# A three-stage decoder layer on one core: half splits in every step, and turns of rows and heads placed in earlier steps

## What was changed

GpSimd's two halves of a split stand in two successive steps from step 2 on, and the moves stand two steps apart. Rows of cross-attention and later are taken one step sooner; a self-attention row u is turned at the end of step u+4 instead of in the middle of step u+5, into `ps_y` instead of `ps_x`. The heads' quotient of cross-attention is turned at the end of its own step, also into `ps_y`. Output products, logits, routing and experts stand one step sooner, and the last step is 46. VectorE normalises ahead of the second pair of maxima, and has three of GpSimd's rows.

```diff
--- before.py
+++ after.py
@@ -39,7 +39,7 @@
 
 PARTS = 4
 
-POOL_ROWS = range(B, U - GB)
+POOL_ROWS = range(B + 3, U - GB)
 
 RB = B // 2
 
@@ -61,59 +61,61 @@
     5: (("context_k", 1),),
     6: (("context_v", 1),),
     7: (("context_x", 2),),
-    9: (("cross_q", 0),),
+    8: (("cross_q", 0),),
     10: (("context_k", 2),),
     11: (("context_v", 2),),
-    13: (("cross_q", 1),),
+    12: (("cross_q", 1),),
     14: (("context_x", 3), ("offset", 0)),
     15: (("context_k", 3),),
-    17: (("cross_q", 2),),
+    16: (("cross_q", 2),),
     18: (("context_v", 3),),
-    21: (("y", 1), ("cross_q", 3)),
-    32: (("y", 12), ("expert", 0)),
-    33: (("expert", 2),),
-    34: (("expert", 4),),
-} | {t: (("y", t - 20),) for t in range(20, 32) if t != 21}
+    19: (("y", 0),),
+    20: (("y", 1), ("cross_q", 3)),
+    32: (("y", 13), ("expert", 2)),
+    33: (("y", 14), ("expert", 4)),
+    34: (("y", 15),),
+} | {t: (("y", t - 19),) for t in range(21, 32)}
 LATE = {
     -3: (("split_a", 4),),
     -2: (("move", 3), ("split_b", 4), ("add", 5)),
     -1: (("split_a", 5),),
     0: (("move", 4), ("split_b", 5)),
-    1: (("move", 5), ("add", 6), ("split_a", 6)),
-    2: (("split_b", 6), ("add", 7)),
-    3: (("split_a", 7),),
-    4: (("move", 6), ("split_b", 7)),
-    5: (("move", 7),),
-    6: (("split_a", 8), ("split_b", 8)),
-    8: (("move", 8),),
-    9: (("split_a", 9), ("split_b", 9)),
-    10: (("move", 9),),
-    11: (("split_a", 10), ("split_b", 10)),
-    12: (("move", 10), ("experts_in", 0)),
-    13: (("split_a", 11), ("split_b", 11)),
-    14: (("move", 11),),
-    15: (("split_a", 12), ("split_b", 12)),
-    16: (("move", 12),),
-    17: (("split_a", 13), ("split_b", 13)),
-    18: (("move", 13),),
-    19: (("split_a", 14), ("split_b", 14)),
-    20: (("move", 14),),
-    21: (("split_a", 15), ("split_b", 15)),
+    1: (("add", 6), ("add", 7)),
+    2: (("move", 5), ("split_a", 6)),
+    3: (("split_b", 6),),
+    4: (("move", 6), ("split_a", 7)),
+    5: (("split_b", 7),),
+    6: (("move", 7), ("split_a", 8)),
+    7: (("split_b", 8),),
+    8: (("move", 8), ("split_a", 9)),
+    9: (("split_b", 9),),
+    10: (("move", 9), ("split_a", 10)),
+    11: (("split_b", 10),),
+    12: (("move", 10), ("split_a", 11), ("experts_in", 0)),
+    13: (("split_b", 11),),
+    14: (("move", 11), ("split_a", 12)),
+    15: (("split_b", 12),),
+    16: (("move", 12), ("split_a", 13)),
+    17: (("split_b", 13),),
+    18: (("move", 13), ("split_a", 14)),
+    19: (("split_b", 14),),
+    20: (("move", 14), ("split_a", 15)),
+    21: (("split_b", 15),),
     22: (("move", 15),),
-    26: (("logits", 0),),
-    29: (("logits", 1), ("route_max", 0)),
-    30: (("route_first", 0),),
-    31: (("route_second", 0), ("route_gates", 0)),
-    32: (("y", 13), ("expert", 1)),
-    33: (("y", 14), ("logits", 2), ("expert", 3)),
-    34: (("y", 15), ("expert", 5)),
-    35: (("expert", 6),),
-    36: (("expert", 7),),
-    37: (("logits", 3), ("route_max", 1)),
-    38: (("route_first", 1),),
-    39: (("route_second", 1), ("route_gates", 1)),
-} | {32 + b: (("expert", b),) for b in range(8, B)}
-FIRST, LAST = -AHEAD, 32 + B - 1
+    25: (("logits", 0),),
+    28: (("logits", 1), ("route_max", 0)),
+    29: (("route_first", 0),),
+    30: (("route_second", 0), ("route_gates", 0)),
+    31: (("expert", 0), ("expert", 1)),
+    32: (("logits", 2), ("expert", 3)),
+    33: (("expert", 5),),
+    34: (("expert", 6),),
+    35: (("expert", 7),),
+    36: (("logits", 3), ("route_max", 1)),
+    37: (("route_first", 1),),
+    38: (("route_second", 1), ("route_gates", 1)),
+} | {31 + b: (("expert", b),) for b in range(8, B)}
+FIRST, LAST = -AHEAD, 31 + B - 1
 
 
 SINGLES = {"self_x": "act", "self_v": "act", "expert": "dve"}
@@ -346,10 +348,6 @@
             else:
                 read_pair(eng, kind, g)
 
-        def rows_before(t):
-
-            return sum(row_unit(s, 5) is not None for s in range(FIRST, t))
-
         def rows_of(eng, r):
 
             if r in POOL_ROWS:
@@ -357,12 +355,16 @@
             else:
                 eng.wait_ge(xh_done, NG + r + 1 - (len(POOL_ROWS) if r > POOL_ROWS[-1] else 0))
 
+        def self_row(t):
+
+            return t - 4 if 0 <= t - 4 < B else None
+
+        def cross_row(t):
+
+            return t - 5 if crossing(t - 5) else None
+
         def row_unit(t, late):
-
-            for u in (t - late, t - late - 1):
-                if live(u) and crossing(u) == (u == t - late - 1):
-                    return u
-            return None
+            return t - late if live(t - late) else None
 
         def move_terms(eng, n, k):
 
@@ -623,9 +625,8 @@
                 if live(u + AHEAD):
                     pe.wait_ge(shift_sb, u + AHEAD + 1)
                 need(pe, ot_sb, u)
-                need(pe, row_sb, rows_before(u + 2))
-                if crossing(u - 2):
-                    pe.wait_ge(att_sb, u - 2 - B + 1)
+                if cross_row(u + 1) is not None:
+                    pe.wait_ge(row_sb, cross_row(u + 1) + 1)
                 for a in range(2):
                     for s in range(2):
                         for j in range(4):
@@ -650,26 +651,22 @@
                     scores(t + AHEAD, 0)
                 if live(t):
                     shifted(t, 0)
-                r = row_unit(t, 5)
+                r = cross_row(t)
                 if r is not None:
                     rows_of(pe, r)
                     pe.wait_ge(ot_sb, min(t - 1, U))
                     need(pe, row_sb, r)
-                    if crossing(t - 4):
-                        pe.wait_ge(att_sb, t - 4 - B + 1)
                     pe.transpose(ps_x[:, 0:C], xh[r // GB % 2][:, r % GB, :], ident_s).then_inc(row_ps, 1)
-                u = t - 3
-                if crossing(u):
-                    pe.wait_ge(att_done, u + 1)
-                    pe.wait_ge(ot_sb, u + 2 if live(u + 1) else u + 1)
-                    pe.transpose(ps_x[:, 384:384 + N], att[u % 2][:, :, :].rearrange("n h d -> n (h d)"),
-                                 ident_s).then_inc(att_ps, 1)
                 if t >= 0:
                     turn_shift(t + AHEAD - 1)
                 u = t - 2
                 if live(u):
                     pe.wait_ge(ot_sb, u + 1)
                     need(pe, att_done, u)
+                    if self_row(t - 1) is not None:
+                        pe.wait_ge(row_sb, self_row(t - 1) + 1)
+                    if crossing(t - 3):
+                        pe.wait_ge(att_sb, t - 3 - B + 1)
                     for a in range(2):
                         last = pe.transpose(ps_y[:, N * a:N * a + N], ot[u % 2][:, a, :], ident_s)
                     last.then_inc(ot_ps, 1)
@@ -686,6 +683,17 @@
                     shifted(t, 1)
                 if live(t - 1):
                     weigh(t - 1)
+                u = t - 2
+                if crossing(u):
+                    pe.wait_ge(att_done, u + 1)
+                    pe.transpose(ps_y[:, 384:384 + N], att[u % 2][:, :, :].rearrange("n h d -> n (h d)"),
+                                 ident_s).then_inc(att_ps, 1)
+                r = self_row(t)
+                if r is not None:
+                    rows_of(pe, r)
+                    need(pe, row_sb, r)
+                    pe.wait_ge(att_done, t - 1)
+                    pe.transpose(ps_y[:, 256:256 + C], xh[r // GB % 2][:, r % GB, :], ident_s).then_inc(row_ps, 1)
                 for work in LATE.get(t, ()):
                     extra(*work)
 
@@ -802,7 +810,7 @@
                     into = cross_xt[r // GB % 2][:, N * (r % GB):N * (r % GB) + N]
                 else:
                     into = xt_all[:, r - B, :]
-                nc.scalar.copy(into, ps_x[:, 0:C]).then_inc(row_sb, 1)
+                nc.scalar.copy(into, ps_y[:, 256:256 + C] if r < B else ps_x[:, 0:C]).then_inc(row_sb, 1)
 
             def exponentials(u, half):
 
@@ -820,13 +828,7 @@
                     if u >= 3:
                         act.wait_ge(shift_in[(u - 3) % 4], 32 * ((u - 3) // 4 + 1))
                     nc.scalar.copy(shift_t[u % 3][:, :], ps_x[0:4 * HALF, 256:256 + N // 2].bitcast(BF16)).then_inc(shift_sb, 1)
-                u = t - 3
-                if crossing(u):
-                    act.wait_ge(att_ps, u - B + 1)
-                    if crossing(u - 2):
-                        act.wait_ge(pair_full, pair_at["y", u - 2 - B] + 1)
-                    nc.scalar.copy(att_t[u % 2][:, :], ps_x[:, 384:384 + N]).then_inc(att_sb, 1)
-                r = row_unit(t, 5)
+                r = cross_row(t)
                 if r is not None:
                     copy_row(r)
                 for work in MID.get(t, ()):
@@ -838,6 +840,15 @@
                     act.wait_ge(pv, u + 1)
                     need(act, ot_ps, u - 1)
                     nc.scalar.copy(ot[u % 2][:, :, :].rearrange("c r n -> c (r n)"), ps_x[:, 0:2 * N]).then_inc(ot_sb, 1)
+                r = self_row(t)
+                if r is not None:
```

(19 more changed lines are left out.)

## The program it belongs to

```python
# x, ctx: (16, 128, 128) float32; 16 heads of 8 channels
x = x + self_attention(layernorm(x), Wq, Wk, Wv)            # rotary q and k, softmax, no output product
x = x + cross_attention(layernorm(x), ctx, Wq, bq, Wk, bk, Wv, bv, Wo, bo)
h = layernorm(x)
probs = softmax(h @ router_w.T)                             # 8 experts, the best 2 are taken
vals, idx = top_k(probs, 2)
w = vals / (vals.sum(-1) + 1e-6)
x = x + sum over the 2: (h @ expert[idx] + probs[idx]) * w
```

## The kernel as it stood

| | before |
|---|---|
| median of 3 runs | 242.0 us |
| profiled execution | 241.32 us, span 239.4 us |
| TensorE (PE) busy | 192.0 us, 80% |
| VectorE (DVE) busy | 178.6 us, 75% |
| GpSimd (POOL) busy | 167.9 us, 70% |
| ScalarE (ACT) busy | 129.6 us, 54% |
| chain that ended last | PE 36%, POOL 22%, DVE 18%, issue 10%, SPq 5%, ACT 5% |

### Profiler output for the unedited kernel

One profiled execution on the slowest core, in us unless ns is written; L12 is line 12 of the kernel. 1 busy time (PEld: TensorE's weight loads), 2 busy tenths in 40 slices (PEclk: granted clock), 3 DMA queues, 4 the chain that ended last, 5 costly groups with the idle time before them and its releaser, 6 DMA issues.

```text
span 239.4 us, 7076 instructions
## 1 busy us (share of the span) xinstructions
PE 192.0 (80%) x2504; PEld 123.3 (51%) x2504; DVE 178.6 (75%) x477; ACT 129.6 (54%) x281; POOL 167.9 (70%) x345
## 2 busy tenths in 40 slices
PE   7497876879699687868759779599998898979790
PEld 2353436646467464746446556466776554343330
DVE  6799769657589797868866797589876685768872
ACT  2205100458487677657755776567785553550772
POOL 6676795838975849678695887967577455780795
PEclk9979998679999999999997999979997997985998
DMA  5564550343434250535513225130000000000011
GB/s 164 144 175 124 148 140 3 89 112 96 112 79 128 72 136 7 133 84 146 133 44 95 64 78 136 49 92 3 5 5 4 4 0 22 22 25 22 8 39 45
DMA packets 23081, 17.87 MB, mean 75 GB/s; under 512 B 3485, under 2 KB 22534, under 8 KB 23046
## 3 DMA queue, kind: packets, MB, share of 16 engines
q1 hardware_dynamic: 22518, 17.15, 27.0%
q10 hardware_dynamic: 528, 0.26, 0.4%
HBM read 3.41 MB, written 1.05 MB: 19 GB/s over the span
## 4 chain that ended last, share of the span: by engine, by line
PE 36%; POOL 22%; DVE 18%; issue 10%; SPq 5%; ACT 5%; DMA 3%; POOLq 0%; ACTq 0%; DVEq 0%
DVE smax L1013 7%; PE ps_pair L535 5%; PE ps_x L632 4%; POOL rest L1176 4%; PE ps_single L597 4%; SPq L374 3%; PE ps_pair L576 3%; PE ps_single L574 3%; PE ps_y L674 3%; POOL part L1183 3%; PE ps_pair L615 3%; POOL two L1195 2%; POOL part L1173 2%; POOL part L1181 2%; DVE xh L968 2%
## 5 line engine op out<-in xcount | busy, mean ns | idle before, releaser
L1013 DVE TENSOR_REDUCE smax<-ps_single 128x4 f32<-128x512 f32 x122 | 78.2, 683 | 17.5 <-PE ps_single L597 16.3
L811 ACT ACTIVATE probs<-ps_pair 128x1024 f32<-128x1024 f32 x64 | 65.5, 1023 | 25.8 <-PE ps_pair L615 25.4
L632 PE MATMUL ps_x<-probs,vpad 128*32 128x128 f32 x1024 | 36.1, 284 | 0.2
L597 PE MATMUL ps_single<-kst,qst 62*128 62x128 bf16 x488 | 25.5, 225 | 11.1 <-DVE smax L1013 8.8
L615 PE MATMUL ps_pair<-qst,kst 64*128 64x128 bf16 x512 | 27.1, 226 | 4.2 <-DMA qst<-shift_t 3.2
L597 PEld LDWEIGHTS ps_single<-kst,qst 62*128 62x128 bf16 x488 | 15.4, 97 | 29.0 <-DVE smax L1013 17.5
L632 PEld LDWEIGHTS ps_x<-probs,vpad 128*32 128x32 f32 x1024 | 27.1, 113 | 4.7 <-issue 1.8
L1231 POOL CAST shift<-smax 128x16 bf16<-128x16 f32 x32 | 6.8, 212 | 26.0 <-DVE smax L1013 23.0
L615 PEld LDWEIGHTS ps_pair<-qst,kst 64*128 64x128 bf16 x512 | 18.3, 99 | 5.9 <-DMA qst<-shift_t 3.8
L574 PE MATMUL ps_single<-experts_s,vself 128*128 128x512 f32 x32 | 19.2, 684 | 1.6 <-DVE acc L1002 1.6
L1124 POOL TENSOR_TENSOR rstd<-rvar,minus_half 128x1 f32<-128x1 f32 x32 | 18.4, 574 | 2.7
(11 more groups left out here) (141 smaller groups left out, 385.0 us busy)
## 6 DMA issues: line engine op xcount, KB each, us to landing
kst<-part SPq DMA_DIRECT2D x48, 128.0 KB, 2.5
qst<-part SPq DMA_DIRECT2D x48, 128.0 KB, 2.4
qst<-shift_t SPq DMA_DIRECT2D x64, 4.0 KB
out<-hid SPq DMA_DIRECT2D x8, 128.0 KB, 1.8
hid<-in_x SPq DMA_DIRECT2D x1, 768.0 KB, 5.9
experts_s<-in_L_ffn_expert_weights SPq DMA_DIRECT2D x1, 512.0 KB, 4.2
hid<-in_x ACTq DMA_DIRECT2D x1, 256.0 KB, 3.9
constants_s<-in_constants SPq DMA_DIRECT2D x1, 192.0 KB, 3.3
```

The lines of the kernel that those rows point to most:

```text
L597: ins = pe.matmul(banks[a][:, N * p:N * p + N], qst[rows, ring, GB * half + p, cols], kst[rows, ring, GB * half + p, cols], start=True, st ...
L632: last = pe.matmul(ps_x[32 * j:32 * j + 32, N * a:N * a + N], vpad[u % 2][:, 4 * a + j, 32 * s:32 * s + 32], probs[u % 2][:, j // 2, a, (2 ...
L811: nc.scalar.activation(probs[u % 2][:, half, :, :, :].rearrange("m a p n -> m (a p n)"), ps[:, :, :].rearrange("m k n -> m (k n)"), ACT.Ex ...
L1013: nc.vector.tensor_reduce(smax[u % 2][:, a, GB * half:GB * half + GB], ps[:, :].rearrange("n (p m) -> n p m", p=GB), AX.X, ALU.max).then_i ...
```

## Measured

Change in run time: -3.4%.

| | before | after |
|---|---|---|
| median | 241.7 us (4 runs, 240.44 to 242.13) | 233.3 us (4 runs, 232.09 to 234.6) |
| profiled execution | 241.32 us, span 239.4 us | 234.6 us, span 232.3 us |
| shift cast of step 6 to that of step 22 (16 steps) | 77.47 us, 4.84 each | 72.63 us, 4.54 each |
| shift cast of step 28 to the end | 62.3 us | 59.7 us |
| VectorE busy | 178.6 us | 190.6 us |

The ratio after to before is 0.9661, 95% interval 0.9595 to 0.9727: 8.2 us of 241.7. The prediction was 234.0 us in a range of 229.5 to 238.5.

A forecast was written before the change was run, and what follows sets the result against it. The prediction took the self-attention steps to be paced by the chain of waits through GpSimd's shift, delayed by whole splits. From 242.0 us it took 7.0 for shorter steps and 1.0 for the tail: 234.0 us, range 229.5 to 238.5.

The forecast's parts named there:

- Half a split fits into a step without cost: Self-attention half: two steps with half a split in one took 4.09 us each, against 5.89 with a whole split.
- Steps of 4.3 instead of 4.77 us, 7.0 us in all: Steps 6 to 21, one half split each: about 4.3 us a step instead of 4.77, saving 15 x 0.47 = 7.0 us.
- The tail, 1 us, for one step fewer at the end: End of the kernel: quotient, residual, logits and experts move up, one step fewer, saving 1 us.
- The strongest way to the other side: VectorE's earlier normalisation, three more rows and in-order turns settle all steps at 4.85 us: about 243 us; slower 0.07.

## Review

### Why the prediction was right in its sum and off in two terms

The cause of the gain is that GpSimd's splits (of keys and queries into three bfloat16 terms) stand half a split to a step, early enough for the moves (the DMAs of these terms) behind them. The shift, GpSimd's cast of the score maxima in each step, no longer stands in its queue behind a whole split. With the tables of splits, moves and query products alone in the kernel before, the time is 0.9589 of it (0.9502 to 0.9676), steps 6 to 22 fall from 77.47 to 69.07 us, and TensorE's waits for the shift from 10.7 to 1.6 us. With all of the change except the halves and their moves, earlier query products included, it is 0.9901 (0.9837 to 0.9966). The change as a whole, at 0.9661 (0.9595 to 0.9727), gains no more than those tables do.

*Half a split fits into a step without cost.* For GpSimd this held: its share of the chain of waits fell from 22% to 4%. It left out a condition. The halves spread over two steps what was done in one, so a split has to begin a step sooner or its move comes later. With the first half begun where the whole split had stood and each move in the step of the second half, the time was 0.9961 of before (0.9899 to 1.0024), and with moves a step later still 1.0257: TensorE then waited 6.2 and 11.2 us for the DMA of the parts. The change has the query products and first halves a step sooner; that is what keeps its moves at their old steps.

*Steps of 4.3 instead of 4.77 us, 7.0 us in all.* This forecast for the self-attention steps was too large for what the change does: the steps from 6 to 22 took 4.54 us each in place of 4.84, 4.8 us in all. What fails is that the pace was taken from VectorE's busy time of before, as if its work kept its length. In its new place ahead of the second maxima the normalisation runs beside GpSimd's 1.16 us subtraction and takes 1.03 us instead of 0.34, on the engine that now sets the pace; VectorE was busy 190.6 us instead of 178.6. With the normalisation alone put back behind the maxima it took 0.34 us in 12 of 16 steps, the steps took 4.30 us each, 3.9 us less in all, and the kernel 227.2 us. That is 0.9543 (0.9458 to 0.9629) of the kernel before on its chip; against the 0.9661 of the change it is worth about 2.9 us, with intervals that overlap a little. With the subtractions cut to an eighth of their columns and the order left as changed, the normalisation took 0.34 to 0.41 us and the kernel 223.1 us, a time that also holds GpSimd's shorter work. The size forecast, 4.3 us a step, came with the normalisation in its old place (4.30, and 4.32 with the tables alone), not with the change.

The Trainium skill, in "SBUF — State Buffer", section "SBUF: two separate sides", says that GpSimd and a VectorE operation in a two-port mode, or with two inputs in SBUF, share one pair of SBUF ports as an exclusive lock: the one that starts first holds it for its whole instruction, and the other waits. The traces agree in the main: 1.03 us beside the subtraction, 0.34 us clear of it, and the quotient, which reads PSUM, 0.29 us beside it. They don't show in which mode the normalisation runs, and they don't settle the lock to the letter: the normalisation ends 0.08 us after the recorded end of the long subtraction and not a full 0.34 us, though 0.31 us after that of the shortened one.

*The tail, 1 us, for one step fewer at the end.* Too small: from step 28 to the end 62.3 us became 59.7, 2.6 us. Three kernels with the new tail (the change, the normalisation put back, the shortened subtractions) took 58.9 to 59.7 us there; four with the old one (the kernel before, the two with half splits alone, the tables alone) took 61.0 to 63.1. Where the mean granted clock of the stretch was 0.94 in both, it was 58.9 and 59.1 us with the new tail and 61.0 with the old, so about 2 us of it is not the clock. The 1 us had been judged from the idle time of one stretch of 6 us; which of the earlier turns and products gave how much was not separated.

*The strongest way to the other side.* It named VectorE's earlier normalisation, three more rows and the turns at each step's end as what would hold all steps at 4.85 us. The first of these came: it held most steps at 4.49 us and took back part of the gain instead of all of it. TensorE did not wait for a turned row there, and the three rows were not run by themselves. That the two misses, 2.2 us too much and 1.6 us too little, nearly cancel is luck, so a sum that met the time is no proof of its terms.

The terms of the profiled pair add up: 4.84 us less over steps 6 to 22 together, 0.39 from there to step 28, 2.58 in the tail, less 0.71 up to step 6, 7.1 us in all, which is 239.4 - 232.3. Of the 0.71, 0.30 us stand already at the first shift cast (39.41 us, before 39.11). Ahead of it the same eight matmuls from 11.6 us on took 6.73 us in place of 5.40, and the mean granted clock from 11 to 19 us was 0.58 against 0.79. The other 0.41 us arise by step 6, in steps some of which the change alters too; their cause is open.

### What to carry to other kernels

When a task is cut in halves to free an in-order queue, look at what stands behind its second half: here halves without an earlier start only moved the wait to the DMA and to the queue that issues it (0.9961 and 1.0257 of the time before, against 0.9589 with the earlier start). When an operation on VectorE is moved, look at what GpSimd does at that moment, since a neighbour tripled its length here (0.34 to 1.03 us), and take the pace of a stage from durations that hold for the new neighbours. And check each term of a forecast against the trace even where the sum is met.

### What the runs showed of the hardware

A VectorE operation with one SBUF tensor in and out (128x128 float32, two scalars for each partition) took 0.34 us clear of GpSimd's split, 1.01 to 1.05 us beside a GpSimd subtraction of 1.16 us and 0.58 us beside a GpSimd cast of 0.61 us, while maxima and quotient, which read PSUM, kept 0.6 to 0.7 and 0.29 us beside it.
